# First layer of a graph network: one-hots built and turned a slot further ahead, chunk maxima scanned, carried back and taken later in their slot

**Profile.** The page is one execution under the profiler, slowest core; times in us unless marked ns, Lnnn a source line. Parts: engine busy times, 40 slices in busy tenths (PEclk is TensorE's granted clock), DMA queues, the critical chain, the costliest instruction groups (busy, mean ns, idle before and its releaser), DMA issues. The chain is left out here.

```text
span 1556.3 us, 22240 instructions
## 1 busy us (share of the span) xinstructions
PE 1236.5 (79%) x5219; PEld 915.5 (59%) x5219; DVE 1066.0 (68%) x2575; ACT 886.4 (57%) x2613; POOL 834.2 (54%) x864
## 2 busy tenths in 40 slices
PE   6874978888788888787788886398878889888886
PEld 5662656655666666565664464265656567666663
DVE  5660677887778777777777895365666666666666
ACT  2220777877677777777776373264655555555530
POOL 3026166666566666566660205466666666666660
PEclk9986999999899999999999887699999999999988
DMA  6146166666566666666663013233333333333342
GB/s 185 63 133 195 40 169 175 181 179 180 153 173 171 177 178 168 166 168 175 166 171 119 21 41 116 61 92 95 92 96 91 94 94 93 94 95 94 89 120 68
DMA packets 78766, 195.69 MB, mean 126 GB/s; under 512 B 15690, under 2 KB 34546, under 8 KB 78644
## 3 DMA queue, kind: packets, MB, share of 16 engines
q0 software_dynamic: 54000, 169.58, 39.5%
q1 hardware_dynamic: 21134, 21.50, 4.4%
q10 hardware_dynamic: 3510, 3.20, 0.6%
HBM read 180.98 MB, written 13.24 MB: 125 GB/s over the span
## 5 line engine op out<-in xcount | busy, mean ns | idle before, releaser
L734 POOL DMA_INDIRECT ring<-qv_tab,v_src x440 | 439.7, 999 | 355.5 <-PE bank L868 165.8
L1468 POOL DMA_INDIRECT y_ring<-y_tab,e_idx x381 | 369.7, 970 | 280.7 <-issue 95.5
L795 ACT ACTIVATE ring<-ring 128x65 f32<-128x65 f32 x1720 | 431.8, 336 | 0.0
L1617 DVE SCALAR_TENSOR_TENSOR kx<-bank,rdeg,kx 128x256 f32 x440 | 212.7, 483 | 229.8 <-PE bank L1567 147.9
L1567 PE MATMUL bank<-y_ring,hot 128*128 x880 | 268.7, 419 | 121.8 <-DVE hot L1578 84.0
L854 PE MATMUL bank<-kx,hotT 128*128 x880 | 260.9, 425 | 98.4 <-issue 53.3
L868 PE MATMUL bank<-ring,hot 128*128 128x265 f32 x880 | 276.6, 415 | 9.8 <-issue 5.4
L1567 PEld LDWEIGHTS bank<-y_ring,hot 128*128 128x128 f32 x880 | 163.8, 201 | 200.9 <-issue 175.0
L1502 ACT ACTIVATE src_hot<-src_off,piece_id 128x640 fp32r<-128x640 f32 x175 | 144.2, 824 | 229.9 <-PE bank L1548 100.7
L1548 PE MATMUL bank<-y_parts,src_hot 128*128 128x512 f32 x875 | 274.0, 445 | 1.3 <-ACT src_hot L1503 0.8
L854 PEld LDWEIGHTS bank<-kx,hotT 128*128 128x128 f32 x880 | 177.9, 211 | 160.2 <-issue 132.3
(11 more groups left out here) (269 smaller groups left out, 981.3 us busy)
## 6 DMA issues: line engine op xcount, KB each, us to landing
ring<-qv_tab,v_src POOLq DMA_INDIRECT x440
qv_tab<-qv_out SPq DMA_DIRECT2D x25, 264.0 KB, 2.0
y_ring<-y_tab,e_idx POOLq DMA_INDIRECT x381
y_tab<-acc SPq DMA_DIRECT2D x12, 256.0 KB, 2.6
out_dram<-kx ACTq DMA_DIRECT2D x24, 128.0 KB
xs<-in_x_dram SPq DMA_DIRECT2D x4, 640.0 KB, 12.4
kx<-in_x_dram SPq DMA_DIRECT2D x4, 640.0 KB
src_i<-in_src_dram SPq DMA_DIRECT2D x35, 64.0 KB
```

The lines of the kernel that those rows point to most:

```text
L734: pool.indirect_dma_start(one_step(r, 0, PITCH), None, qv_tab, bass.IndirectOffsetOnAxis(ap=v_src[:, r:r + 1], axis=0)).then_inc(got[r % R ...
L795: A.activation(part, part, ACT.Copy, scale=one_step(r, EX + h, EX + h + 1)).then_inc(scaled, 1)
L1468: pool.indirect_dma_start(y_ring[:, e % RH, :], None, y_tab, bass.IndirectOffsetOnAxis(ap=e_idx[:, e:e + 1], axis=0)).then_inc(y_got[e % R ...
L1617: V.scalar_tensor_tensor(row, bank[r % SB][:, 0:D], rdeg[:, bass.ds(tiles[r % U], 1)], row, ALU.mult, ALU.add).then_inc(sums_added, 1)
```

**Starting point.**

| | before |
|---|---|
| time, median of 3 (lowest to highest) | 1561.19 us (1556.02 to 1566.05) |
| profiled execution, time and span | 1558.3 us, span 1556.3 us |
| busy over the span: TensorE, weight loads, VectorE, ScalarE, GpSimd | 79%, 59%, 68%, 57%, 54% |
| mean granted TensorE clock | 0.916 |
| gathers of q and v by GpSimd (L734) | 440, mean 999 ns, 439.7 us busy |

**Reference program.**

```python
def _L0_gnn_ref(feat, src, dst, Wq, bq, Wk, bk, Wv, bv, Wskip, bskip, Wgate, bgate, ln_w, ln_b, prelu_a):
    q = (feat @ Wq.T + bq).reshape(n, H, D)
    k = (feat @ Wk.T + bk).reshape(n, H, D)
    v = (feat @ Wv.T + bv).reshape(n, H, D)
    e = jnp.einsum('ehd,ehd->eh', q[src], k[dst]) * scale
    m = jax.ops.segment_max(e, dst, num_segments=n)
    ex = jnp.exp(e - m[dst])
    denom = jax.ops.segment_sum(ex, dst, num_segments=n)
    sa = ex / denom[dst]
    agg = jax.ops.segment_sum(sa[:, :, None] * v[src], dst, num_segments=n)
    ...

h = jnp.maximum(_layernorm(x, axis=-1), 0.0)
x = x + _L0_gnn_ref(h, src, dst, ...)
h = jnp.maximum(_layernorm(x, axis=-1), 0.0)
x = x + _L1_gnn_ref(h, edge_weight1, L1_gnn_W, L1_gnn_b, src, dst)
```

**Patch.** TensorE transposes the one-hots of slot g+2 in slot g (before: g+1), VectorE builds those of slot g+3 (before: g+2), at the end of its slot, and ScalarE copies those of slot g+2 behind the third of its four scalings. On TensorE the third sum of a slot comes behind the first spread, and the fourth behind the second. In the slot that follows a chunk, VectorE scans the rows behind the second multiply, and takes the maxima and shifts the scores behind the reduction; TensorE carries back behind the third sum.

```diff
--- before.py
+++ after.py
@@ -796,29 +796,26 @@
 
                 act.wait_ge(tables_set, 1)
                 copy_hot(0)
+                copy_hot(1)
                 for g in range(GR + LAG - 1):
                     v = g - (LAG - 1)
                     if v >= 0:
                         if v % PER == 0:
                             exponentials(v // PER)
                         scale_v(v, 0)
-                        if v % PER > 0:
-                            scale_v(v, 1)
-                    if g + 1 < GR:
-                        copy_hot(g + 1)
-                    if v >= 0:
-                        if v % PER == 0:
-                            scale_v(v, 1)
-                            if v > 0:
-                                fade_of(v // PER)
+                        scale_v(v, 1)
+                        if v % PER == 0 and v > 0:
+                            fade_of(v // PER)
                         if v < SHARED:
                             scale_v(v, 2)
-                        if v < SHARED:
-                            scale_v(v, 3)
                     if g < len(KEYS_IN_SLOT):
                         for T in range(keys_by[g], keys_by[g + 1]):
                             act.wait_ge(keys_done, T - KEYS_AHEAD + 1)
                             A.copy(kx[:, T, :], sum_bank[T % 3][:, 0:D]).then_inc(keys_kept, 1)
+                    if g + 2 < GR:
+                        copy_hot(g + 2)
+                    if 0 <= v < SHARED:
+                        scale_v(v, 3)
                     if g < NG:
                         zero_acc(g)
                     if g % PER == 1 and g < GR:
@@ -909,6 +906,7 @@
                 pe.wait_ge(tables_set, 1)
                 tiles = load_node_tiles(pe, 0)
                 turn_hot(0)
+                turn_hot(1)
                 for m in range(PAIRS):
                     spread_k(0, m, tiles)
                 for g in range(GR + LAG):
@@ -923,12 +921,6 @@
                         turn_rows(g // PER - 1)
                     if v >= 0:
                         sum_v(v, 1)
-                    if g + 1 < GR:
-                        turn_hot(g + 1)
-                    if chunk_begins:
-                        carry_back(g // PER - 1)
-                    if v >= 0:
-                        sum_v(v, 2)
                     if g < len(KEYS_IN_SLOT):
                         for T in range(keys_by[g], keys_by[g + 1]):
                             make_keys(T)
@@ -938,12 +930,18 @@
                         if Q * (g + 2) > KEYS_AHEAD and g < LAG:
                             pe.wait_ge(keys_kept, min(NT, Q * (g + 2)) - KEYS_AHEAD)
                         spread_k(g + 1, 0, tiles)
+                    if v >= 0:
+                        sum_v(v, 2)
+                    if chunk_begins:
+                        carry_back(g // PER - 1)
+                    if g + 2 < GR:
+                        turn_hot(g + 2)
                     if chunk_ends:
                         turn_scores(g // PER)
+                    if g + 1 < GR:
+                        spread_k(g + 1, 1, tiles)
                     if v >= 0:
                         sum_v(v, 3)
-                    if g + 1 < GR:
-                        spread_k(g + 1, 1, tiles)
                     if v + 1 > 0 and (v + 1) % PER == 0 and v + 1 < GR:
                         spread_fade((v + 1) // PER)
                     if g % PER == 2 and g < GR:
@@ -1062,6 +1060,7 @@
                 V.tensor_copy(top[:, 0:1], starts[:, 0:1]).then_inc(tables_set, 1)
                 build(0)
                 build(1)
+                build(2)
                 tiles = coming = load_node_tiles(dve, 0)
                 for g in range(GR + LAG):
                     v = g - LAG
@@ -1084,44 +1083,41 @@
                         mask(g // PER)
                         if v >= 0:
                             add_sum(v, 1, tiles)
-                        if g + 2 < GR:
-                            build(g + 2)
                         scan_on(g // PER)
                         if v >= 0:
                             add_sum(v, 2, tiles)
                         scan_back(g // PER)
                         if v >= 0:
                             add_sum(v, 3, tiles)
+                        if g + 3 < GR:
+                            build(g + 3)
                         continue
                     if g < GR:
                         multiply(g, 0)
+                    if v >= 0:
+                        add_sum(v, 0, tiles)
+                    if g < GR:
+                        multiply(g, 1)
                     if chunk_begins:
                         scan_rows(g // PER - 1)
                         top_of_both(g // PER - 1)
                     if v >= 0:
-                        add_sum(v, 0, tiles)
+                        add_sum(v, 1, tiles)
+                        add_sum(v, 2, tiles)
                     if g < GR:
-                        multiply(g, 1)
-                    if v >= 0:
-                        add_sum(v, 1, tiles)
+                        reduce(g)
                     if chunk_begins:
                         top_of_from(g // PER - 1)
-                    if g + 2 < GR:
-                        build(g + 2)
-                    if chunk_begins:
                         top_of_to(g // PER - 1)
-                    if v >= 0:
-                        add_sum(v, 2, tiles)
-                    if chunk_begins:
                         shift_scores(g // PER - 1)
-                    if g < GR:
-                        reduce(g)
                     if v >= 0 and v % PER == PER - 1 and v + 1 < GR:
                         coming = load_node_tiles(dve, (v + 1) // PER)
                     if chunk_begins and g >= 2 * PER:
                         open_top(g // PER - 1)
                     if v >= 0:
                         add_sum(v, 3, tiles)
+                    if g + 3 < GR:
+                        build(g + 3)
 
         stage.close()
         first_tables.close()
```

**Outcome.** The kernel now needs 1.7% less time.

The change makes the kernel faster: 1537.68 us against 1567.25 us (medians of 10 runs each on one chip), a ratio of 0.9829 with a 95% interval of 0.980 to 0.9857. In two later sets of runs, on two chips, the kernel before ran faster (1537.29 and 1535.73 us) and the change was worth less: 0.9869 (0.9811 to 0.9927) and 0.992 (0.9886 to 0.9953).

The account below looks back on a forecast made before the run. The prediction took a chain inside each slot (transpose of the one-hots, copy, first spread) as the bound, with no engine full. Of 37.9 + 46.3 = 84.2 us, two fifths, 34 us, would be gained: 1561 - 34 = 1527 us, range 1490 to 1562.

Parts of the forecast that it names:

- The copy's wait goes: Before TensorE's first spread in each slot: the 37.9 us wait for copied one-hots and 46.3 us called issue can go.
- Two fifths of 84.2 us remain as gain: Over the slots: of 37.9 + 46.3 us removable before the spread, about 34 us reaches the end; VectorE and gathers limit it.
- The chunk's maxima come later and count for nothing: In the slot after a chunk: maxima come one to two us later, their exponentials are used most of a slot later; 0 us counted.
- The prediction's way to a slower kernel: Sums behind spreads delay gathers; multiply's wait grows about 1 us in each of 110 slots, near 1587 us; over 1% slower: 0.13.

**Why the prediction's direction and range held, and where its steps failed.**

The prediction was 1527 us, 34 us less than before, with a range of 1490 to 1562 us; measured were 1537.68 us, 29.6 us less than the kernel before beside it. That the gain came so near to 34 us is in part luck: in two later sets of runs, on two chips, the same change gave 16.4 and 14.2 us. Its steps:

**The copy's wait goes: it did.** It said that TensorE's wait for the copied one-hots, 37.9 us, and most of 46.3 us put down to issue before the same spread could go. After the change the first has all but vanished (1.7 us; 6.0 and 1.6 us in two later traces of the change) and 29.5 us of the second are left.

**Two fifths of 84.2 us remain as gain, since VectorE and the gathers come close behind: the sum came out near, the reason did not.** This is the step that failed. It took the wait for a part of every slot. But at full clock a chunk of five slots takes as long with the change (30.2 us) as without (29.7 to 30.4 us): there nothing of the wait comes back, and TensorE's pauses from 200 to 770 us add up to 98 us after against 101 us before, as other waits took the place of this one; they are shorter, 7 of them over 1.5 us instead of 27. Of the 20.5 us between the spans of the two profiled executions 18.4 us lie in 14 of the 22 chunks, and there in those that the kernel before stretched to 31 us and more, all with some time at the lower granted clock.

**The main cause of the measured gain is that stretched chunks have become shorter and rarer:** before the change seven of 14 chunks took over 32 us, the longest 34.5 us, and after it one did. All three parts of the change have a share.
- The lead of the one-hots. Put alone into the kernel before, it took 5.0 us off the whole (ratio 0.9965, 0.9942 to 0.9987); the kernel before measured against itself differed as much (0.9964), so this alone is not clear of noise. What the traces add is that with the lead a TensorE at its lower clock lengthens a chunk less. Fitted over 14 chunks, each us at the lower clock goes with 0.13 to 0.21 us more of the chunk in the three traces that have the lead and the old places of the sums, and with 0.43 to 0.52 us in the four traces without the lead; with the chunks cut at other slots it is 0.12 to 0.32 and 0.29 to 0.59. In the change itself too little time is at the lower clock for such a fit. An extra matmul in each slot (28 us more of TensorE's time in 70 slots) lengthened these by 3.5 us in the change.
- The chunk's maxima, together with the lead. On the same chip the lead with the later maxima took 1527.59 us, 10.8 us less than the kernel before and 5.8 us less than the lead alone, at a granted clock of 0.93 over 70 slots. So these 10.8 us do not come from a higher clock.
- The later places of the third and fourth sum, which make the stretches rarer. On one chip the change took 1521.52 us, and with these two sums put back to their old places 1528.93 us. With the sums back the granted clock over 70 slots was 0.92 instead of 0.98, some 68 instead of 17 us at 1.2 GHz; the 70 slots took 429.9 instead of 420.8 us. TensorE did not stand less with the later sums (69.8 us of these slots, against 66.5 us), but in fewer long pauses: 8 of over 1.5 us instead of 17. The four traces of the kernel after, with or without the extra matmuls, have 3 to 8 such pauses in the 70 slots and 7 to 19 us at the lower clock; the seven traces of all the other kernels have 12 to 23 and 37 to 68 us. That the pauses make the clock fall is argued from this, and no run shows it by itself.

The Trainium skill, in "TensorE: Matmul & The Clock Gate" under "HAM oscillation — how this bites in real kernels", tells of a matmul kernel whose wait for a DMA in each round makes the clock fall every time, and that a restructured loop was the remedy. Here too a reordered loop raised the clock, from 0.92 to 0.98, though TensorE's idle time came to about as much in both orders. The same page of the Trainium skill, under "Terms", puts the penalty at the throttled time times the share of the clock that is taken, which is half of it here. The traces of the kernel before come near that, with 0.48 and 0.43 us for each us at the lower clock (correlations 0.80 and 0.86); the kernels with the lead do not, with 0.13 to 0.21 us, and between the two orders of the sums 51 us more at the lower clock went with 9.1 us. The measurement decides.

**The chunk's maxima come later and count for nothing: they cost nothing, but the step missed a gain.** Moved alone, they left the time where it was (0.9998, 0.9955 to 1.0041): the pause that they took from TensorE came back as a longer wait for the copied one-hots, 54.5 us instead of 37.9 us. With the one-hots a slot ahead that wait is not there to grow, and the later maxima took 5.8 us off.

**The sums' later places were counted as a danger only.** The prediction's way to a slower kernel was that ring places come free later and that the multiply waits longer for gathered rows. That wait did not grow: from 230 to 810 us VectorE stood 3.8 and 4.3 us before its multiplies for another queue in two traces of the kernel before, and in three traces of the change not at all. In place of a loss these places gave 0.5%.

**The clock was left out.** The prediction read TensorE's busy share and waits, and gave no part to its clock, although the window that it read (500 to 600 us) showed 0.94. A higher clock is not the whole gain, as 10.8 us came at a clock of 0.93; but 7.4 us on one chip went with a clock of 0.98 instead of 0.92. One matmul more in each slot of the kernel before was no way to it: the clock was 0.96, and the kernel slower (1.0057).

What sets the 30 us of a chunk at full clock stays open. It is not TensorE's work, as the extra matmuls show (29.9 us with 27.0 instead of 25.0 us of it); VectorE's adds and TensorE's sums wait for each other, and no run separates these from the gathers. That the low clock makes the chunks long, rather than both coming from the same pauses, is not shown either; the nearest to it is the change with the two sums put back, where the length of a chunk follows its time at the lower clock with a correlation of 0.98. Each trace of the change keeps one or two chunks of 32.6 to 33.5 us, and no run tells what stretches them.

**What to carry to other kernels.**

Compare stretches of equal work at equal clock before putting a gain down to a removed wait: here the ordinary stretch did not change, and only the stretched ones did. Work that another engine has to turn around (transpose, copy, use) can be started a round early; what it buys may be tolerance of a slow round rather than a shorter one. A part that gains nothing by itself should be tried again beside the others: here the later maxima were worth nothing alone and 5.8 us with the lead. Where two orders do the same work, look at the granted clock of both, and at the long pauses and not only at the idle time in all. And compare within one set of runs on one chip: traces of two sets looked alike here (426.5 and 426.7 us) and hid what the sums' places are worth.

**What the runs showed of the hardware.**

- The order of the same instructions changes the granted clock: over the same 70 slots (1665 and 1666 instructions on TensorE by the records) it was 0.98 in one order and 0.92 in the other, with TensorE idle 69.8 and 66.5 us, so not by less idle time.
- More work did not keep it at full speed: with 103 matmuls added to the kernel before it was 0.96 (0.93 in two traces without them), and in the change 0.98 with them and 0.98 to 0.99 without.
- The same kernel before took 1567.25, 1538.43, 1537.29 and 1535.73 us as the median in four sets of runs, each on one chip, and the change 1537.68, 1520.92 and 1521.52 us in three of them: the gain of one change ran from 0.8 to 1.7%.
